# Column attention of a Flamingo-style block: other order of scores and helpers, operand stacks gathered through device memory

### What does this kernel compute?

```python
def _L0_xattn_ref(q, k, v):            # q = layernorm(x), k = v = ctx_2048
    b, d, m = q.shape                  # 16, 256, 512
    c = v.shape[1]
    h = 8
    qh = q.reshape(b * h, d // h, m)   # 128 groups of 32 rows x 512 columns
    kh = k.reshape(b * h, d // h, -1)
    vh = v.reshape(b * h, c // h, -1)
    scale = 1.0 / jnp.sqrt(jnp.asarray(d // h, dtype=q.dtype))
    qk = jnp.einsum('bdm,bdn->bmn', qh, kh) * scale
    sm = jax.nn.softmax(qk, axis=-1)
    ret = jnp.einsum('bmn,bcn->bcm', sm, vh)
    return ret.reshape(b, c, m)

x = x + jnp.tanh(g_xattn[0]) * _L0_xattn_ref(_layernorm(x, axis=-1), ctx_2048, ctx_2048)
# then a dense and expert layer, a memory attention, and a routed expert layer
```

### Which lines change?

- `scores` runs two blocks ahead of its place where it ran four ahead; `scores` and `scores_t` alternate strictly, and the transposes of V come after `values`.
- VectorE's reciprocals, statistics and the Newton steps stand between the groups of four reductions; ScalarE evacuates before the first exponential of k = 1; GpSimd adds the residual of tile t - 1, not t - 2, and does it between `k_lo` and `q_lo`.
- At the start the first tile of x is loaded and normalized alone, and the Q stacks of tiles 0 and 1 are issued by GpSimd.
- From tile 2 on, `k_nat` and `q_nat` are each stored to device memory with one transfer, and each stack is filled by three transfers from there.

```diff
-            def stack_k(t, heads):          # and stack_q: 8 transfers a tile each
...
+            def store_k(t):
+                sp.wait_ge(k_lo_ready, t + 1)
+                sp.dma_start(split_d[0, t].rearrange("n p d -> p n d"), k_nat[:, t % 2].bitcast(F32)
+                             ).then_inc(k_stored[t % 2], 16)
+            def store_q(t):
+                sp.wait_ge(q_lo_ready, t + 1)
+                sp.dma_start(split_d[1, t].rearrange("n p d -> p n d"), q_nat[:, t % 2].bitcast(F32)
+                             ).then_inc(q_stored[t % 2], 16)
+            def gather(stack, side, t, planes):
+                for n, plane in enumerate(planes):
+                    src = split_d[side, t, plane]
+                    sp.dma_start(stack[ROWS * n:ROWS * n + ROWS, t % 3].bitcast(F32),
+                                 bass.AP(tensor=src.tensor, offset=src.offset,
+                                         ap=[[D, ROWS], [ROWS * D, HEADS], [1, D]])).then_inc(stacked[t % 3], 16)
+            def gather_k(t):
+                sp.wait_ge(k_stored[t % 2], 16 * (t // 2))
+                if t >= 3:
+                    sp.wait_ge(ring_filled, item(t - 3, NT - 1, HEADS - 1) + 1)
+                gather(k_stack, 0, t, (0, 0, 1))
+            def gather_q(t):
+                sp.wait_ge(q_stored[t % 2], 16 * (t // 2))
+                gather(q_stack, 1, t, (0, 1, 1))
...
             for t in range(TILES):                       # SyncE
                 load_ctx(t + 3)
-                stack_k(t + 2, every)
+                gather_k(t + 2)
+                gather_q(t + 2)
+                move_max(t + 1, 0)
                 move_max(t + 1, 1)
-                stack_q(t + 2, every)
+                store_k(t + 3)
                 move_max(t + 1, 2)
-                if t % QUAD == 1:
-                    load_x(t // QUAD + 3)
+                store_q(t + 3)
+                if t % QUAD == 1 and t // QUAD + 3 < QUADS:
+                    load_x(t // QUAD + 3, 0, QUAD, x_loaded[t // QUAD + 3])
                 move_max(t + 1, 3)
-                move_max(t + 2, 0)
...
             for t in range(TILES):                       # GpSimd
-                residual(t - 2)
                 k_lo(t + 3)
+                residual(t - 1)
                 q_lo(t + 3)
...
                 for k in range(NT):                      # ScalarE
-                    exps(t, k, 0)
                     if k == 1:
                         evacuate(t - 1, even, 0)
                         evacuate(t - 1, denominators, 1)
+                    exps(t, k, 0)
...
+                for k in range(NT):                      # VectorE
+                    for n in range(NT):
+                        maximum(NT * (HEADS * (t + 1) + k) + AHEAD + n)
+                    if k == 0:
+                        statistics(t + 2 * QUAD - 1)
...
+                    if k == 1:
+                        reciprocals(t - 1, 0)
+                    if k == 2:
+                        reciprocals(t - 1, 1)
...
                 for k in range(NT):                      # TensorE
-                    ahead = (t + 1, k + 1) if k + 1 < HEADS else (t + 2, 0)
-                    scores(*ahead, 0)
-                    scores_t(t, k, 0)
...
-                    scores_t(t, k, 3)
-                    if k == 2:
-                        v_transpose(t + 1)
-                    scores(*ahead, 3)
+                    for h in range(HEADS):
+                        scores(NT * (HEADS * (t + 1) + k) + AHEAD + h)
+                        scores_t(t, k, h)
                     if k == 0:
                         values(t - 1, NT - 1)
                     else:
                         values(t, k - 1)
+                    if k == 2:
+                        v_transpose(t + 1)
```

More of the change, by code:

```diff
@@ L137, in build_constants, with column_attention @@
     return c
-def column_attention(nc, c, x_in, ctx_in, x_res, weights, raw, raw_loaded):
+def column_attention(nc, c, x_in, ctx_in, split_d, x_res, weights, raw, raw_loaded):
     D = x_in.shape[2]
@@ L144, in column_attention @@
     HEADS = 4
+    every = range(HEADS)
     ROWS = P // HEADS
@@ L149, in column_attention @@
     RING = 3
+    AHEAD = 2
     QUADS = TILES // QUAD
@@ L187, in column_attention @@
         ctx_loaded = [sem(f"ctx_loaded{n}") for n in range(3)]
+        first_x = sem("first_x")
+        first_k = [sem(f"first_k{h}") for h in range(HEADS)]
+        first_q = [sem(f"first_q{h}") for h in range(HEADS)]
+        second_q = sem("second_q")
+        k_stored = [sem(f"k_stored{n}") for n in range(2)]
+        q_stored = [sem(f"q_stored{n}") for n in range(2)]
         stacked = [sem(f"stacked{n}") for n in range(3)]
@@ L207, in item, with wait_stacked, k_landed, q_landed @@
             return 1 + PER_TILE * t + HEADS * k + h + (1 if k == 3 and t + 1 < TILES else 0)
-        def stack_full(t):
-            return 256 * (t // 3 + 1)
+        def wait_stacked(eng, t, heads):
+            if t == 0:
+                for h in heads:
+                    eng.wait_ge(first_k[h], 32)
+                    eng.wait_ge(first_q[h], 32)
+            elif t == 1:
+                eng.wait_ge(stacked[1], 128)
+                eng.wait_ge(second_q, 128)
+            else:
+                eng.wait_ge(stacked[t % 3], 96 * (t // 3) + (0, 128, 96)[t % 3])
+        def k_landed(t, h):
+            return first_k[h] if t == 0 else stacked[t % 3]
+        def q_landed(t, h):
+            return first_q[h] if t == 0 else second_q if t == 1 else stacked[t % 3]
+        def stack_q(eng, t):
+            if t >= TILES:
+                return
+            eng.wait_ge(q_lo_ready, t + 1)
+            for h in every:
+                eng.dma_start(q_stack[0:2 * ROWS, t % 3, h, :].bitcast(F32),
+                              q_nat[rows_of(h), t % 2, :, :].bitcast(F32)).then_inc(q_landed(t, h), 16)
+                eng.dma_start(q_stack[2 * ROWS:STACK, t % 3, h, :].bitcast(F32),
+                              q_nat[rows_of(h), t % 2, 1, :].bitcast(F32)).then_inc(q_landed(t, h), 16)
+        def part_of(t):
+            return 0 if t == 0 else t // QUAD + 1
         def max_rows(t):
@@ L219, in _, with load_x @@
         def _(sp):
-            def load_x(q):
+            def load_x(q, n, m, landed):
                 if q < QUADS:
-                    sp.dma_start(x_res[:, QUAD * q:QUAD * q + QUAD, :],
-                                 x_t[:, QUAD * q:QUAD * q + QUAD, :]).then_inc(x_loaded[q], 16)
+                    sp.dma_start(x_res[:, QUAD * q + n:QUAD * q + m, :],
+                                 x_t[:, QUAD * q + n:QUAD * q + m, :]).then_inc(landed, 16)
             def load_ctx(t):
@@ L231, in load_ctx, with stack_k @@
                 sp.dma_start(ctx_nat[:, t % 3, :], ctx_t[t]).then_inc(ctx_loaded[t % 3], 16)
-            def stack_k(t, heads):
+            def stack_k(t):
                 if t >= TILES:
@@ L238, in stack_k @@
                     sp.wait_ge(ring_filled, item(t - 3, NT - 1, HEADS - 1) + 1)
-                for h in heads:
+                for h in every:
                     hi, lo = (k_nat[rows_of(h), t % 2, n, :].bitcast(F32) for n in range(2))
                     sp.dma_start(k_stack[0:2 * ROWS, t % 3, h, :].bitcast(F32),
-                                 hi.unsqueeze(1).broadcast_to([ROWS, 2, D])).then_inc(stacked[t % 3], 16)
-                    sp.dma_start(k_stack[2 * ROWS:STACK, t % 3, h, :].bitcast(F32), lo).then_inc(stacked[t % 3], 16)
-            def stack_q(t, heads):
+                                 hi.unsqueeze(1).broadcast_to([ROWS, 2, D])).then_inc(k_landed(t, h), 16)
+                    sp.dma_start(k_stack[2 * ROWS:STACK, t % 3, h, :].bitcast(F32), lo
+                                 ).then_inc(k_landed(t, h), 16)
+            def store_k(t):
+                if t >= TILES:
+                    return
+                sp.wait_ge(k_lo_ready, t + 1)
+                sp.dma_start(split_d[0, t].rearrange("n p d -> p n d"), k_nat[:, t % 2].bitcast(F32)
+                             ).then_inc(k_stored[t % 2], 16)
+            def store_q(t):
                 if t >= TILES:
@@ L260, in move_max @@
                              maxima[:, h, :].bitcast(F32)).then_inc(max_row[t % 2][h], 16)
[L262 to L270, removed]
+            load_ctx(0)
+            load_x(0, 0, 1, first_x)
+            load_ctx(1)
+            load_x(0, 1, QUAD, x_loaded[0])
+            load_ctx(2)
+            stack_k(0)
+            stack_k(1)
+            load_x(1, 0, QUAD, x_loaded[1])
             for h in every:
                 move_max(0, h)
-            stack_q(1, every)
-            move_max(1, 0)
+            store_k(2)
+            store_q(2)
+            load_x(2, 0, QUAD, x_loaded[2])
             for t in range(TILES):
                 load_ctx(t + 3)
-                stack_k(t + 2, every)
+                gather_k(t + 2)
+                gather_q(t + 2)
+                move_max(t + 1, 0)
                 move_max(t + 1, 1)
```

(119 more changed lines are left out.)

### What does the profiler show before the change?

The page is one execution under the profiler, slowest core; times in us unless marked ns, Lnnn a source line. Parts: engine busy times, 40 slices in busy tenths (PEclk is TensorE's granted clock), DMA queues, the critical chain, the costliest instruction groups (busy, mean ns, idle before and its releaser), DMA issues. The chain is left out here.

```text
span 1997.1 us, 28864 instructions
## 1 busy us (share of the span) xinstructions
PE 1823.8 (91%) x10088; PEld 1355.7 (68%) x10088; DVE 1369.0 (69%) x2566; ACT 738.7 (37%) x1406; POOL 524.1 (26%) x351
## 2 busy tenths in 40 slices
PE   3999999999997899999999732999999999999996
PEld 1544544544544798898898732888888878888885
DVE  4788888878775688888888755666655545555553
ACT  2666666666654122222232200332333323232321
POOL 2122232322221000000000000325344444434342
PEclk9999999999998899999999955999999999999998
DMA  4444444534531011101101120324343333434232
GB/s 146 129 109 121 125 119 112 126 93 101 149 74 43 11 42 55 63 32 63 63 32 63 53 106 21 106 85 123 123 134 111 101 112 100 136 117 122 90 100 27
DMA packets 116858, 181.59 MB, mean 91 GB/s; under 512 B 31112, under 2 KB 31112, under 8 KB 116752
## 3 DMA queue, kind: packets, MB, share of 16 engines
q1 hardware_dynamic: 100880, 146.62, 25.1%
q0 software_dynamic: 7168, 16.78, 4.1%
q10 hardware_dynamic: 8704, 16.78, 2.2%
HBM read 104.36 MB, written 25.17 MB: 65 GB/s over the span
## 5 line engine op out<-in xcount | busy, mean ns | idle before, releaser
L446 DVE TENSOR_REDUCE maxima<-ps_s 128x1 fp32r<-128x512 f32 x512 | 320.2, 684 | 121.9 <-PE ps_s L501 121.8
L372 ACT ACTIVATE probs<-ps_st 128x512 f32<-128x512 f32 x512 | 274.8, 605 | 227.9 <-PE ps_st L509 227.8
L1424 POOL TENSOR_TENSOR w_lo<-w_raw,w_hi 128x512 fp32r<-128x512 f32 x128 | 223.4, 1745 | 426.5 <-ACT w_hi L1417 411.0
L501 PE MATMUL ps_s<-k_stack,q_stack 96*128 96x512 f32 x512 | 242.1, 480 | 33.1 <-DMA q_stack<-q_nat 24.2
L1632 DVE CAST hidden_hi<-hidden 128x512 fp32r<-128x512 f32 x128 | 56.9, 444 | 305.0 <-ACT hidden L1582 154.4
L501 PEld LDWEIGHTS ps_s<-k_stack,q_stack 96*128 96x128 f32 x512 | 158.5, 310 | 155.0 <-issue 52.8
L1582 ACT ACTIVATE hidden<-ps_h 128x512 f32<-128x512 f32 x128 | 76.6, 599 | 461.6 <-PE ps_h L1705 461.6
L1431 DVE TENSOR_TENSOR w_lo<-w_raw,w_hi 128x512 fp32r<-128x512 f32 x128 | 216.7, 1694 | 0.0
L1705 PE MATMUL ps_h<-rows_t_hi,w_hi 128*128 128x512 f32 x512 | 206.4, 403 | 1.7 <-DVE rows_t_lo L1610 1.4
L1705 PE MATMUL ps_h<-rows_t_lo,w_hi 128*128 128x512 f32 x512 | 203.8, 398 | 2.3 <-issue 2.3
L1705 PE MATMUL ps_h<-rows_t_hi,w_lo 128*128 128x512 f32 x512 | 203.5, 397 | 0.0
(11 more groups left out here) (233 smaller groups left out, 3436.3 us busy)
## 6 DMA issues: line engine op xcount, KB each, us to landing
w_raw<-in_L_ffn_W SPq DMA_DIRECT2D x64, 1024.0 KB, 7.5
k_stack<-k_nat SPq DMA_DIRECT2D x128, 128.0 KB, 2.5
q_stack<-q_nat SPq DMA_DIRECT2D x128, 128.0 KB, 2.5
x_res<-in_x SPq DMA_DIRECT2D x8, 1024.0 KB, 5.8
ctx_nat<-in_ctx SPq DMA_DIRECT2D x32, 256.0 KB, 3.0
k_stack<-k_nat SPq DMA_DIRECT2D x128, 64.0 KB, 2.1
q_stack<-q_nat SPq DMA_DIRECT2D x128, 64.0 KB, 2.1
mem_raw<-in_ctx SPq DMA_DIRECT2D x16, 512.0 KB, 3.7
```

The source lines that it names most:

```text
L372: nc.scalar.activation(probs[:, k % 2, h, :], ps_st[n % RING][:], ACT.Exp, scale=SCALE).then_inc(ring_read, 1)
L446: nc.vector.tensor_reduce(maxima[:, h, j:j + 1], ps_s[(NT * n + j) % RING][:], AX, ALU.max).then_inc(reduced, 1)
L501: nc.tensor.matmul(ps_s[n % RING][:], q[:, j, :], k_stack[0:STACK, t % 3, h, :], start=True, stop=True).then_inc(s_done, 1)
L1424: self.nc.gpsimd.tensor_tensor(self.w1[1][:, r], self.raw(t)[0], self.w1[0][:, r], ALU.subtract).then_inc(self.w1_lo_done, 1)
```

### How long did it take before?

| | before |
|---|---|
| profiled execution | 1998.99 us |
| its span | 1997.1 us |
| column attention's tiles, us 100 to 600 of the span: PE busy | 95.3 + 95.3 + 96.0 + 94.7 + 96.6 us |
| the same, DVE busy | 82.3 + 82.2 + 82.4 + 80.7 + 73.9 us |
| DMA share in these five stretches | 0.45, 0.47, 0.48, 0.39, 0.44 |
| bytes moved there | 115, 122, 120, 96, 112 GB/s |
| first `scores` / first `scores_t` on PE | 26.12 us / 46.72 us |

### What was expected?

TensorE was taken to set the tiles' pace, now waiting for the last head's maxima: 31 x 2.4 + 15 - 25 - 14, about 50 us, taken as 44 for overlap; forecast 2042 us, 8 in 10 between 2005 and 2078.

### Faster or slower?

The edit cost 2.6% of the run time.

| | before | after |
|---|---|---|
| median | 1999.07 us (4 runs, 1996.58 to 2001.94) | 2052.11 us (4 runs, 2046.22 to 2057.03) |
| ratio | | 1.0264, 95% interval 1.0229 to 1.0298 |
| profiled span | 1997.1 us | 2054.8 us |
| end of column attention's last matmul | 623.8 us | 679.5 us |
| first `scores_t` | 46.72 us | 36.73 us |

Of the 57.7 us between the two spans 55.8 us are there when column attention ends, although it now starts its transposed scores 10 us sooner.

What follows compares the result with a forecast made beforehand.

Steps and rivals of the forecast that it cites:

- The chain q_lo, store, maxima: Block k = 3: last head's maxima stand behind the store of Q, which waits for q_lo; every tile waits 1.3 to 2.7 us.
- the landing: Last head's maxima, after block k = 3 starts: 7.0 us at best, about 8.4 us behind the store's 512 KB; wanted at 5.7.
- The residual ahead of q_lo: GpSimd, block k = 3: the residual, itself waiting for the second reciprocal, moves q_lo's end from 3.9 to 4.5 us.
- The load of x ahead of the maxima: SyncE's queue, five tiles: a 1 MB load also ahead of the maxima adds some 3 us each, 15 in the sum.
- The gains of the new order and start: Tiles near 17.0 us from 17.86, 25 us over 31 tiles; some 14 us of the 46.7 before first transposed scores.
- the 89 us of the prediction: Forecast loss before gains: 31 x 2.4 us of waits for the maxima, plus 15 us for the loads of x.
- The traffic: DMA: 1 MB more a tile beside about 2 MB, at a share near 0.46, should still fit, with little room.
- strongest rival: SyncE's queue: q_lo early enough, small transfer not held by the store, gains whole, 1960 us; chance of faster 0.17.

Runs made afterwards that it cites:

- direct stacks: The change with stacks filled directly between partitions by eight transfers an operand, no stores or gathers, all new orders kept: 1951.36 us, ratio 0.9765.

### Why was the prediction right in its direction and its size, and where its terms missed?

**The main cause.** SyncE issues in program order, and the change puts the last head's maxima (2 KB, which TensorE needs at the next tile's start) behind a 512 KB store that waits for GpSimd, and in five tiles behind a 1 MB load too. TensorE waited 63.1 us for these maxima in 28 tiles. With that one transfer issued ahead of the store and the load, and nothing else altered, the kernel took 1976.42 us in place of 2052.11 us; before the change it took 1998 to 1999 us. So this order costs 75.7 us, more than the whole loss of 53 us. The shorter lead takes part in it: with `scores` four blocks ahead most of these maxima landed over 4 us before TensorE wanted them, with two blocks, and issued first, 2.1 us before. The store in its place with the longer lead was not tried.

**The chain q_lo, store, maxima.** The forecast said that the last head's maxima would stand behind a store that waits for q_lo, GpSimd's low part of Q, and be late in every tile. The trace shows it step by step: q_lo ends at 303.05, the store is issued at 303.08, the maxima at 303.50, and TensorE goes on at 306.13 us. The size of the wait was forecast too large for an ordinary tile: 2.4 us, where 0.8 to 1.4 us were measured in most. Counted from the start of block k = 3 (298.75 us), q_lo's end was put at 4.5 us and came at 4.3, and the need of TensorE was put at 5.7 us and came at 5.9 where nothing held the maxima. The term that missed is the landing: with the store's issue and its bytes ahead the maxima were put at 8.4 us and landed at 7.3 us, 2.6 us after their issue. With direct stacks and only the wait for q_lo added, which leaves out both the store's issue and its bytes, most waits were of 0.17 us; the kernel took 20.4 us more than without that wait, about half of it in the five tiles with a load of x.

**The residual ahead of q_lo.** The forecast had GpSimd's residual, now ahead of q_lo, make it later. It does, by about 0.5 us: q_lo began at 301.78 us, 0.56 us after ScalarE's q_hi had ended (300.59 + 0.63), where it followed q_hi by 0.08 us before the change. The maxima were some 1.5 us late in all. This share was read from the trace and not tried alone.

**The load of x ahead of the maxima.** Forecast at some 3 us more in five tiles, 15 us. Measured waits in those tiles were 5.7 to 8.0 us, and with the load issued last the kernel took 26.9 us less. The term was too small because the maxima landed only when the load had: it took 6.7 to 8.8 us, where its median before the change was 5.8 us, and the maxima behind it 6.5 to 8.7 us. In the kernel it follows a store, and the next tile's gathers start behind it; which of the two slows it was not tried. The load needs the held store ahead of it to do harm: with direct stacks it stood ahead of the maxima as well, but was issued some 3 us sooner than they were, and no tile waited for them. The Trainium skill (DMA: Bandwidth & Descriptors, Queues, rings and completion order) says that each DMA engine takes descriptors in ring order, and that a transfer's semaphore increment lands only after that engine's earlier writes. By that rule, the trace agrees: the last head's 2 KB landed 1.9 us after their issue with nothing large just ahead, 2.6 us behind the store, and 0.2 to 0.4 us after the load where a load stood ahead.

**The clock, a term the prediction did not have.** After a wait TensorE ran at a granted clock of 0.56 for 3.9 us, and eight `values` matmuls took 1.94 us in place of 1.06 us. Over the tiles the granted clock was 0.90 to 0.93, against 0.98 to 1.00 before. From its first transposed scores to its last `values` matmul attention took 642.8 us in the change and 559.9 us with the maxima issued first. Of these 82.9 us TensorE was idle for 54.1, and for the other 28.7 us it was longer busy with the same 3177 matmuls. It was busy at the lower clock for 68.8 us and for 17.0 us; half of that difference is 25.9 us, so the clock accounts for nearly all of the 28.7. Single tiles show the same: after waits of 1.3 us a tile took 18.2 us where the clock stayed up and 19.8 us where it fell.

**Luck in the total.** The forecast lay 10 us from the measured time although its terms were off: waits too long in ordinary tiles, too short behind the load of x, no cost of the clock, and gains too small. These errors made up for each other.

**The gains of the new order and start.** The forecast put them at 25 us over the tiles, which would take 17.0 us in place of 17.86, and at 14 us at the start. With the same order and direct stacks the kernel took 1951.36 us, 46.6 us less than before; its first transposed scores came 9.8 us sooner, and its attention ended 47.5 us sooner (576.3 and 623.8 us). The order is thus worth about 38 us in the tiles: it lifts TensorE's busy time from 95 to 99.8 us in 100. From tile 2 to tile 26 the trace has 18.1 us a tile before and 16.7 us with direct stacks. TensorE's waits in the tiles fell from 22.7 us, 10.7 of them for the denominators' evacuation and 7.8 for VectorE's reductions, to 1.3 us; which of the moved instructions brings how much was not tried. The loss to be explained was therefore about 100 us (2052.11 - 1951.36), not the 89 us of the prediction.

**The traffic.** The forecast held that the extra 1 MB a tile would still fit. In most tiles it did: with the maxima first, at a DMA share of 0.69 to 0.75 against 0.46 to 0.52 with direct stacks, they took the same 16.6 to 17.2 us. The route still costs 25.1 us. In the profiled executions attention took 20.6 us more, 10.3 us of it idle time and 10.3 us a longer busy time, and six tiles account for 20.2 us. In these a load of x or of the next stage's weights stands ahead of the load of V's and K's source, and ScalarE waits 17.1 us for that one. So what is left of the cost also looks like one of order in SyncE's queue; no run moved these loads to show it.

**The way to a faster kernel.** The forecast's strongest rival supposed that q_lo comes early and the small transfer isn't held by the store, with the gains whole, at 1960 us. It was ruled out by the order of issue; once that order was changed, the time was 1976 us.

### What carries over to other kernels?

A queue that issues in program order is a chain of its own. When a large transfer is put into it, list each small one behind it with the time at which its reader needs it, and place the large one after those that are due first; here one issue moved ahead of two others turned a ratio to before of 1.026 into 0.989. A shorter lead uses up the time that such a transfer has in hand, so that time has to be counted again when the lead is cut. Price a wait of TensorE with the slow matmuls that may follow it, not with its idle time alone.

### What was not expected?

- The clock did not fall after every wait. A wait of 1.12 us was followed by `values` groups of 1.93 and 1.86 us, but in the run with the load of x last one of 1.85 us was followed by groups of 1.07 and 1.04 us, both far into steady tiles. The length of a wait alone doesn't tell its price.
- Fewer transfers were not faster. Three gathers of 256 KB landed after 5.2 us (K) and 7.0 us (Q), where the direct transfers of 64 and 128 KB took 2.1 to 2.5 us each; they save issues of SyncE (0.6 us each, 16 a tile), but with direct stacks these were on no path that TensorE waited for.
- The store to memory itself was quick: in the change 512 KB landed in a median of 2.8 us.
- A median over all transfers of one kind misleads: with the last head's maxima issued first the median of all maxima in us 300 to 400 rose from 3.5 to 5.7 us, while the last head's fell from 2.6 to 1.9 us.
